# A fused vision block of tokens, retention and routed experts: residual copy, low halves and order tables

### Which function is being tuned?

```python
h = concat([cls, patches(x) @ W + b], 1) + pos_embed      # 197 rows of 192
h = concat([h, txt], 1)                                   # 229 rows
...
u = layernorm(h)
Q, K = xpos(u @ Wq), xpos(u @ Wk)                         # 6 heads of 128
scores = Q @ K^T * 128**-0.5 * decay_mask
o = groupnorm(scores @ (u @ Wv))                          # per image and head, over 64 x 229
h = h + (o * silu(u @ Wg)) @ Wo
...
u = layernorm(h)
w, idx = gate(u)              # softmax, best 2 of 4 groups of 2 experts, best 2 experts
y = expert_ffn(u)             # 8 experts: swiglu((u@W1+B1) * (u@W3+B3)) @ W2 + B2
h = h + sum(w * y[idx]) + shared_ffn(u)
```

### Which lines change?

- A new step `copy` on ScalarE copies the embedded rows `hid` to `hid2`, and `add_attn` adds to `hid2`; so `hid` is free for the next pair's `tokens` before `attn_out`. `embed` and `attn_out` write banks 2 and 3 of `psF` in place of `psA`.
- `turn_2`, `low_2`, `lo_1`, `norm_2`, `hi_2`, `lo_2`, `scaled.5`, `rstd_2` and some others are marked `.late`: they are put in the next turn's order, for the pair before.
- Low halves: all high parts are stored negated, TensorE adds the negated high part to the bank with a matmul by the identity (`low_1`, `low_2`, `x_low`), and ScalarE rounds the bank out (`lo_1`, `lo_2`, `x_lo`). VectorE's subtractions go.
- The scaling of both layer norms goes from VectorE to ScalarE, with the mean's product on GpSimd.
- The sums of the group norm are accumulated by ScalarE while it copies the retained rows (`Square` and `Identity` over half a bank each), in place of VectorE's statistics.
- The ranking for the gate compares differences with signed tiny constants: three steps where there were four, twice.
- All five order tables are rewritten.

```diff
 
 TENSOR = in_order("""
-    up.0  project.0  project.1  up.1  project.2  project.3  g_turn.0  project.4  x_in.0  project.5  project.6
-    project.7  project.8  up.2  project.9  down.0  project.10  project.11  project.12  project.13  score.0.0  up.3
-    score.0.1  score.1.0  project.14  score.1.1  project.15  score.2.0  mix.0.0  g_turn.1  score.2.1  mix.0.1  pos
-    score.3.0  down.1  score.3.1  score.4.0  mix.1.0  mix.1.1  score.4.1  score.5.0  score.5.1  mix.2.0  gate_in.0
-    mix.2.1  g_turn.2  gate_in.1  down.2  gate_in.2  g_turn.3  x_in.1  head_sums  embed.0  up.4  down.3  up.5
-    attn_out.0  attn_out.1  embed.1  g_turn.4  g_turn.5  down.4  down.5  turn_2  turn_1
+    project.0  project.1  turn_2.late  project.2  project.3  low_2.late  project.4  project.5  up.0  project.6
+    project.7  up.1  project.8  project.9  project.10  project.11  project.12  project.13  score.0.0  g_turn.0
+    score.0.1  score.1.0  x_in.0  score.1.1  project.14  x_low.0  score.2.0  project.15  up.2  mix.0.0  g_turn.1
+    score.2.1  mix.0.1  down.0  up.3  score.3.0  score.3.1  mix.1.0  down.1  g_turn.2  score.4.0  mix.1.1  pos
+    score.4.1  score.5.0  down.2  score.5.1  gate_in.0  g_turn.3  mix.2.0  mix.2.1  x_in.1  gate_in.1  head_sums
+    x_low.1  gate_in.2  up.4  embed.0  embed.1  g_turn.4  up.5  attn_out.0  attn_out.1  down.3  turn_1  down.4
+    g_turn.5  low_1  down.5
 """)
 
 
 SCALAR = in_order("""
-    half.0  logits.0  change.0  change.1  logits.1  tanh.0  half.1  change.2  g_copy.0  exp  change.3  change.4
-    x_hi.0  change.5  change.6  change.7  half.2  change.8  change.9  value.0  value.1  change.10  change.11  value.2
-    tanh.1  value.3  half.3  g_copy.1  retained.0  tanh.2  retained.1  tanh.3  gate_tanh.0  retained.2  g_copy.2
-    gate_tanh.1  scaled.2  gate_tanh.2  g_copy.3  x_hi.1  scale_b.0  scale_a.0  scale_a.1  scale_b.1  scale_b.2
-    half.4  scale_a.2  scaled.3  half.5  tanh.4  tanh.5  g_copy.4  g_copy.5  scaled.4  scaled.5  hi_2  hi_1
+    lo_1.late  norm_2.late  change.0  scaled.5.late  change.1  hi_2.late  change.2  change.3  lo_2.late  change.4
+    change.5  half.0  logits.0  change.6  change.7  logits.1  half.1  change.8  change.9  tanh.0  exp  value.0
+    value.1  change.10  g_copy.0  change.11  x_hi.0  x_lo.0  tanh.1  value.2  value.3  half.2  g_copy.1  retained.0
+    half.3  tanh.2  g_copy.2  retained.1  tanh.3  scaled.2  copy  g_copy.3  retained.2  x_hi.1  x_lo.1  half.4
+    scale_a.0  gate_tanh.0  gate_tanh.1  scale_b.0  scale_b.1  scale_a.1  tanh.4  scale_b.2  scale_a.2  gate_tanh.2
+    g_copy.4  half.5  norm_1  tanh.5  scaled.3  hi_1  scaled.4  g_copy.5
 """)
 
 
 PICKS_ALL = 27
-PICKS = 44
+LAST_PICK = 43
+PICK_NUMBERS = [k for k in range(LAST_PICK + 1) if k not in (10, 16)]
+PICKS = len(PICK_NUMBERS)
+TINY = -float(2.0 ** -126)
 ONE_BITS = 0x3F800000
 VECTOR = in_order("""
-    prod.0  pick.0  clip_e.0  clip_o.0  lin.0  cos.0  cos.1  pick.1  sin.0  pick.2  glu.0  sin.1  cos.2  sin.2  prod.1
-    cos.3  sin.3  pick.3  pick.4  cos.4  clip_e.1  sin.4  x_lo.0  cos.5  cos.6  sin.5  pick.5  clip_o.1  pick.6  sin.6
-    cos.7  pick.7  sin.7  prod.2  cos.8  pick.8  cos.9  finish.0  pick.9  clip_e.2  pick.10  sin.8  sin.9  masked.0.0
-    lin.1  cos.10  masked.0.1  pick.11  cos.11  pick.12  pick.13  masked.1.0  pick.14  masked.1.1  pick.15  pick.16
-    glu.1  pick.17  prod.3  pick.18  clip_o.2  pick.19  masked.2.0  lin.2  masked.2.1  pick.20  masked.3.0  sin.10
-    row_stats.0  masked.3.1  clip_o.3  pick.21  sin.11  pick.22  clip_e.3  masked.4.0  lin.3  masked.4.1  masked.5.0
-    masked.5.1  pick.23  glu.2  fate.0  pick.24  pick.25  glu.3  pick.26  row_stats.1  finish.1  row_stats.2
-    gate_mul.0  moments.0  gate_mul.1  pick.27  moments.1  gate_mul.2  moments.2  pick.28  pick.29  variance.0
-    pick.30  variance.1  pick.31  variance.2  variance.3  x_lo.1  factors.0  pick.32  factors.1  factors.2  pick.33
-    fate.1  pick.34  prod.4  clip_e.4  pick.35  pick.36  prod.5  clip_e.5  clip_o.4  lin.4  clip_o.5  pick.37
-    add_attn.0  pick.38  glu.4  lin.5  add_attn.1  glu.5  stats_2  tokens  pick.39  stats_1  norm_2  pick.40  norm_1
-    lo_2  pick.41  pick.42  lo_1  pick.43
+    pick.38.late  pick.39.late  pick.40.late  pick.41.late  pick.42.late  cos.0  sin.0  cos.1  sin.1  pick.43.late
+    cos.2  sin.2  cos.3  sin.3  cos.4  pick.0  cos.5  prod.0  sin.4  clip_e.0  sin.5  clip_o.0  cos.6  pick.1  cos.7
+    sin.6  sin.7  lin.0  pick.2  cos.8  prod.1  cos.9  pick.3  glu.0  sin.8  sin.9  masked.0.0  pick.4  cos.10
+    masked.0.1  pick.5  clip_o.1  cos.11  masked.1.0  pick.6  clip_e.1  pick.7  sin.10  pick.8  lin.1  pick.9
+    masked.1.1  pick.11  fate.0  pick.12  glu.1  pick.13  sin.11  pick.14  pick.15  prod.2  pick.17  clip_o.2
+    clip_e.2  finish.0  masked.2.0  masked.2.1  lin.2  pick.18  masked.3.0  glu.2  pick.19  prod.3  masked.3.1
+    clip_e.3  finish.1  masked.4.0  pick.20  clip_o.3  pick.21  masked.4.1  lin.3  pick.22  pick.23  masked.5.0
+    pick.24  pick.25  glu.3  pick.26  masked.5.1  variance.0  variance.1  pick.27  pick.28  variance.2  factors.0
+    fate.1  factors.1  factors.2  prod.4  pick.29  clip_o.4  gate_mul.0  clip_e.4  lin.4  glu.4  tokens.0  gate_mul.1
+    pick.30  pick.31  gate_mul.2  pick.32  tokens.1  stats_1  prod.5  pick.33  add_attn.0  pick.34  clip_e.5  pick.35
+    add_attn.1  clip_o.5  pick.36  lin.5  stats_2  glu.5  pick.37
 """)
 
 GPSIMD = in_order("""
-    by_sin.0  by_sin.1  by_sin.2  by_sin.3  by_sin.4  by_sin.5  by_sin.6  by_sin.7  by_sin.8  by_sin.9  by_sin.10
-    by_sin.11  scatter.0  scatter.1  scatter.2  add.0  scatter.3  gn_rstd  add.1  gated.0  gated.1  gated.2  scatter.4
-    add.2  scatter.5  add.3  scatter.6  scatter.7  rstd_2  add.4  rstd_1  add.5  add.6
+    rstd_2.late  add.3.late  by_sin.0  by_sin.1  by_sin.2  by_sin.3  add.4.late  by_sin.4  by_sin.5  add.5.late
+    by_sin.6  by_sin.7  by_sin.8  by_sin.9  add.6.late  by_sin.10  by_sin.11  scatter.0  scatter.1  add.0  scatter.2
+    gn_rstd  add.1  scatter.3  scatter.4  gated.0  gated.1  gated.2  scatter.5  scatter.6  rstd_1  scatter.7  add.2
 """)
 SYNC = in_order("""
-    fetch.0  fetch.1  fetch.2  load  fetch.3  store.0  fetch.4  fetch.5  fetch.6  store.1  text
+    fetch.0  fetch.1  fetch.2  fetch.3  load  store.0  fetch.4  store.1  fetch.5  fetch.6  text
 """)
 
 
@@ -228,10 +234,28 @@
     return range(XROUND * a, min(XROUND * (a + 1), FLUSH_TILES if turn_is(p, FLUSH) else TILES))
 
 
+LATE = {step[:-1] for table in (TENSOR, SCALAR, VECTOR, GPSIMD, SYNC) for step in table if step[-1] == "late"}
+
+
+def unmarked(table):
+    return [step[:-1] if step[-1] == "late" else step for step in table]
+
+
+TENSOR, SCALAR, VECTOR = unmarked(TENSOR), unmarked(SCALAR), unmarked(VECTOR)
+GPSIMD, SYNC = unmarked(GPSIMD), unmarked(SYNC)
+
+
+def turn_of(step, u):
+
+    return u - 1 if step in LATE else u
+
+
 LAST_SHARED = [step[1] for step in TENSOR if step[0] == "up" and step[1] in SHARED_GROUPS][-1]
 GROUP_ORDER = [step[1] for step in TENSOR if step[0] == "up"]
 
-FLUSH_TENSOR = [("x_in", 0)] + flush_order([("up", 0), ("x_in", 0), ("g_turn", 1), ("down", 1)])
-FLUSH_SCALAR = [("x_hi", 0)] + flush_order([("half", 0), ("x_hi", 0), ("tanh", 0), ("g_copy", 1), ("scaled", 1)])
-FLUSH_VECTOR = [("x_lo", 0), ("fate", 0)] + flush_order([
-    ("prod", 0), ("clip_e", 0), ("clip_o", 0), ("lin", 0), ("x_lo", 0), ("fate", 0), ("glu", 0)])
+FLUSH_TENSOR = [("x_in", 0), ("x_low", 0)] + flush_order([("up", 0), ("x_in", 0), ("x_low", 0), ("g_turn", 1), ("down", 1)])
+FLUSH_SCALAR = [("x_hi", 0), ("x_lo", 0)] + flush_order([
+    ("half", 0), ("x_hi", 0), ("x_lo", 0), ("tanh", 0), ("g_copy", 1), ("scaled", 1)])
+FLUSH_VECTOR = [("fate", 0)] + flush_order([
+    ("prod", 0), ("clip_e", 0), ("clip_o", 0), ("lin", 0), ("fate", 0), ("glu", 0)])
 FLUSH_GPSIMD = [("add", j) for j in range(FLUSH_TILES)]
 FLUSH_SYNC = [("fill", e) for e in range(E)] + [("fetch", j) for j in range(FLUSH_TILES)]
 FLUSH_TURNED = [step for step in FLUSH_TENSOR if step[0] in ("x_in", "g_turn")]
@@ -301,14 +326,15 @@
         k = flush_uses.index(step)
         if k > 0:
             return FLUSH, flush_uses[k - 1]
-        return LAST, [item for item in uses if exists(LAST, *item)][-1]
-    k = uses.index(step)
...
             def rstd_1(p):
                 pool.wait_ge(s_ln1, nth(LN_OPS, p, LN_OPS - 1))
                 nc.gpsimd.tensor_tensor(rstd1[:, :], rstd1[:, :], neg_half[:, 0:CH], ALU.pow).then_inc(s_rstd1, 1)
+                pool.wait_ge(s_rstd1, nth(2, p, 0))
+                nc.gpsimd.tensor_tensor(mv1[:, :, 0], mv1[:, :, 0], rstd1[:, :], ALU.mult).then_inc(s_rstd1, 1)
...
@@ -839,11 +880,36 @@
                 act.wait_ge(s_x1T, nth(2, p, 0))
                 if later(p):
                     act.wait_ge(s_gproj, nth(HVC, p, -1))
-                nc.scalar.activation(x1A_hi[:, :], psA[:, 2, 0:TT], ACT.Copy).then_inc(s_x1hi, 1)
```

(231 more changed lines are left out.)

141 lines of the change are left out of this document (65 added, 76 removed).

### Where does the old version spend its time?

The page is one execution under the profiler, slowest core; times in us unless marked ns, Lnnn a source line. Parts: engine busy times, 40 slices in busy tenths (PEclk is TensorE's granted clock), DMA queues, the critical chain, the costliest instruction groups (busy, mean ns, idle before and its releaser), DMA issues. The chain is left out here.

```text
span 2734.3 us, 49937 instructions
## 1 busy us (share of the span) xinstructions
PE 2271.6 (83%) x12626; PEld 2008.4 (73%) x12626; DVE 1917.1 (70%) x5964; ACT 1234.1 (45%) x2672; POOL 1289.2 (47%) x1091
## 2 busy tenths in 40 slices
PE   1779888888888888888898888888898888887464
PEld 1668777777787777777787787777787777776353
DVE  4567777777777777777777777777777777776331
ACT  2334445444455445444455444444455445443132
POOL 0234455544544455554544455544544455554223
PEclk6889999999999999999999999999999999998576
DMA  5301222222122222222122222222122222211222
GB/s 148 90 18 51 47 52 56 54 56 55 31 50 51 52 46 56 54 56 55 33 48 51 51 46 56 54 56 55 32 49 51 52 46 56 54 39 38 52 48 28
DMA packets 162209, 141.54 MB, mean 52 GB/s; under 512 B 20756, under 2 KB 155349, under 8 KB 162166
## 3 DMA queue, kind: packets, MB, share of 16 engines
q1 hardware_dynamic: 114310, 89.95, 11.8%
q0 software_dynamic: 47856, 51.08, 11.1%
HBM read 78.66 MB, written 66.01 MB: 53 GB/s over the span
## 5 line engine op out<-in xcount | busy, mean ns | idle before, releaser
L760 POOL TENSOR_TENSOR swap<-swap,rot_tab 128x458 f32<-128x458 f32 x384 | 440.3, 1183 | 370.1 <-ACT swap L855 365.2
L802 POOL DMA_INDIRECT out<-hb,tile_id x217 | 352.6, 1625 | 383.0 <-DMA out<-hb,tile_id 246.2
L791 POOL DMA_INDIRECT slots<-x2row,index x254 | 250.5, 986 | 500.0 <-DVE heads L1333 383.4
L1106 DVE TENSOR_TENSOR qk<-qk,swap 128x458 f32<-128x458 f32 x384 | 274.3, 721 | 36.9 <-POOL swap L760 33.0
L1099 DVE TENSOR_TENSOR qk<-psA,rot_tab 128x458 f32<-128x458 f32 x384 | 239.9, 631 | 62.3 <-ACT swap L855 59.6
L854 ACT ACTIVATE swap<-psA 64x458 f32<-64x458 f32 x384 | 211.8, 552 | 157.3 <-DVE qk L1106 118.2
L1482 PE MATMUL psA<-w_tok,patch 128*128 128x192 f32 (+1 forms) x1536 | 264.7, 329 | 12.5 <-DMA patch<-in_patches 12.5
L1482 PEld LDWEIGHTS psA<-w_tok,patch 128*128 128x128 f32 (+1 forms) x1536 | 250.1, 178 | 12.5 <-issue 12.5
L1444 PE MATMUL psA<-x1A_hi,wA_hi 128*128 128x458 f32 x480 | 203.9, 425 | 39.3 <-DMA w_o<-in_w_o 32.6
L1378 DVE TENSOR_TENSOR hb<-psF,hb 128x384 f32<-128x384 f32 x202 | 105.6, 523 | 186.3 <-ACT hb L932 148.1
L1531 PE MATMUL psA<-qk 128*128 128x229 f32 x768 | 224.5, 374 | 1.9
(11 more groups left out here) (229 smaller groups left out, 5966.2 us busy)
## 6 DMA issues: line engine op xcount, KB each, us to landing
patch<-in_patches SPq DMA_DIRECT2D x32, 1176.0 KB, 6.3
xt<-slots SPq DMA_DIRECT2D x245, 100.5 KB, 5.1
out<-hid SPq DMA_DIRECT2D x64, 96.0 KB
out<-hid SPq DMA_DIRECT2D x64, 75.8 KB
slots<-x2row,index POOLq DMA_INDIRECT x254
slots<-in_c_fill SPq DMA_DIRECT2D x36, 100.5 KB, 2.5
out<-hb,tile_id POOLq DMA_INDIRECT x217, 3.7
hid<-in_txt SPq DMA_DIRECT2D x64, 24.0 KB
```

The lines of the kernel that those rows point to most:

```text
L760: nc.gpsimd.tensor_tensor(s, s, rot_tab[:, k:k + 1, :].to_broadcast([P, 2, T]), ALU.mult).then_inc(s_sin, 1)
L791: nc.gpsimd.indirect_dma_start(slots, bass.IndirectOffsetOnAxis(ap=index[:, slot, c:c + 1], axis=0), x2row[:, c, :], None).then_inc(s_scat ...
L802: nc.gpsimd.indirect_dma_start(out_rows, bass.IndirectOffsetOnAxis(ap=tokens_of[:, j:j + 1], axis=0), hb[:, buffer_of(p, g), j % 2, :], No ...
L1106: nc.vector.tensor_tensor(qk[:, n, :], qk[:, n, :], swap[:, n % 2, :], ALU.add).then_inc(s_rot, 1)
```

### How long did it take before?

| | before |
|---|---|
| time, median of 3 | 2737.72 us (2737.16 to 2738.69) |
| profiled execution: time, span | 2736.07 us, 2734.3 us |
| TensorE matmul busy | 2271.6 us (83%) |
| VectorE busy | 1917.1 us (70%) |
| ScalarE busy | 1234.1 us (45%) |
| GpSimd busy | 1289.2 us (47%) |
| a turn: from `embed.1` at 1203.44 us to `embed.1` at 1278.78 us | 75.3 us |

### What was expected?

TensorE was taken to bound the 75.3 us turn. Terms of -4 (idle), -1.5 (clock), +1.7 (added matmuls) and +0.8 (ScalarE) gave -3.0 us a turn, -93 us over 31 turns: 2645 us, between 2570 and 2730 us.

### Faster or slower?

The edit saved 3.8% of the run time.

The changed kernel takes 2633.7 us (median; 2627.8 to 2637.4) where the kernel before takes 2738.2 us in the same session: a ratio of 0.9616, 95% interval 0.9597 to 0.9634, or 104 us less. The forecast was 2645 us.

A forecast was written before the change was run, and what follows sets the result against it.

The forecast's parts named there:

- Idle time: At a turn's end, before the next projections: about 4 us of TensorE's 5.7 us without a matmul would go.
- 0.8 us for ScalarE: At the turn's start: charge of 0.8 us a turn, as ScalarE must also feed the rotations of twelve projections.
- The clock: Around the turn's end: about 10 us of 24.7 us at the lower level; fewer gaps give back 1.5 us.
- The added matmuls: On TensorE: eight correcting matmuls a turn, 0.17 us each and some wider, cost about 1.7 us a turn.
- correcting round trips: In the flush: added passes TensorE, ScalarE, TensorE, ScalarE, offset by a lighter VectorE; no net change.
- The work moved off VectorE: Over a turn: VectorE loses some 10 us, ScalarE gains about as much, most of it hidden.
- The strongest way to the other side: At the turn's start: ScalarE delays projections and scores, 4 us a turn lost, clock not recovered; about 2790 us; slower 12%.

### Why was the prediction right?

**The main cause.** The kernel became faster, from 2738.2 to 2633.7 us, by its new order: the embedding and both layer norms no longer stand in a row between the output projection and the next pair's first projection. With the new order kept, and the low halves and both norms' scaling put back on VectorE, the kernel took 2601.7 us, a ratio of 0.9487 (0.9465 to 0.9509) to the kernel before. VectorE was busy for 1824.6 us in it, 5% less than before the change. That kernel keeps the parts that the order needs (the copy of the residual, the other banks) and smaller parts of the change: the group norm's sums on ScalarE, the mean's product on GpSimd, the shorter ranking and the shortened transposes. None of these was tried by itself. That it is the norms' place in the order, and not one of the other shifts in the tables, is read from the trace: TensorE's waits before both norms' transposes and for the attention's gated rows fell from 130 to 49 us, and in the 24.7 us before the first projection the time at the lower clock fell from 10.0 to 0.5 us a turn.

**Idle time.** The prediction took off 4 us a turn before the first projection, and put 0.8 us for ScalarE at the turn's start, together -3.2 us. Over the 31 turns the idle time before the first projection fell by 3.3 us, from 6.1 to 2.8. In the 40 us behind it it rose by 1.1 us, from 1.7 to 2.8, where the second norm's chain now runs. The rest of the turn gave 0.7 us. In all it is -2.9 us a turn.

**The clock.** The prediction gave 1.5 us a turn for some 10 us at the lower clock. By the trace's records of the granted clock, a turn had 10.8 us at 1.2 GHz and has 2.3 us now. In one turn of the kernel before, TensorE waited 0.98 us and then 1.44 us for the two norms' rows, until 1212.0 and 1215.4 us, and the granted clock there was 0.50 (window in us; busy us and instructions of PE, PEld, DVE, ACT, POOL; clock; share of DMA; GB/s):

```profile
1212.50:1217.50 5.00, 3.56 (x16) 2.85 (x16) 3.03 (x9) 2.29 (x5) 3.05 (x3) 0.50 0.82 203
```

What the 8.5 us were worth is seen in matmul busy time. In the turns it hardly moved (2096.9 and 2089.7 us), although eight matmuls a turn were added. With the low halves on VectorE in good places, and so without those eight, it is 2032.0 us. So the better clock, together with shorter transposes, saved some 2.1 us a turn. That is an estimate, since that kernel has other waits and 4.6 us a turn at the lower clock. The Trainium skill (page TensorE: Matmul & The Clock Gate, section What's actually happening) also has two levels, set by how busy the engine was recently. The traces agree on the levels, 1.0 and 0.5 being the only granted ones.

**The added matmuls.** They were priced at 1.7 us a turn, from 0.17 us each and some wider. By the same two kernels they kept TensorE busy for 57.7 us more in the turns, 1.9 us a turn, so the price was right. The turn without them was only 1.3 us shorter, since TensorE was idle for 0.6 us a turn more there (209 and 192 us in the turns). In the flush nothing was to change, as a lighter VectorE would offset the correcting round trips: it took 240.9 us before and 241.4 us after, and 235.2 us with the low halves on VectorE.

**The work moved off VectorE.** It was called mostly hidden on both sides, and was. VectorE fell from 1917 to 1584 us and ScalarE rose from 1234 to 1590 us. Adding 24 unused statistics a turn to VectorE (196 us busy) left the time at 2638.2 us. But the forecast counted this work as nearly free and said nothing on where it stands in a queue. That was the larger quantity: with the low halves put back on VectorE, one order gave 2775.2 us and another 2588.7 us. In the slower one TensorE waited 4.3 us a turn for the second norm's low half, although VectorE was only 62% busy.

**The strongest way to the other side**, 4 us a turn lost because ScalarE holds up projections and scores, did not come. ScalarE stands at 60%, and the idle time behind the first projections grew by 1.1 us a turn, which is the most that can be put down to it there.

**What the sum hid.** -3.0 us a turn was forecast and -3.15 measured. By terms that is -2.9 for -3.2 of idle time, about -2.1 for -1.5 of clock, and +1.9 for +1.7 of added matmuls. No term was off by more than 0.7 us, and some of these errors cancelled; that the sum was met to 0.15 us is luck.

**What stays open.** Putting the second norm's chain back before the projections took 2838.1 us, the embedding back behind the output projection 3043.9 us, and both chains back 3217.7 us. All are above the kernel before, so these runs show that the changed kernel depends on the two moves, not how the 104 us divide between them. In each of them a new wait came from the neighbours' order (for the last scaling on ScalarE, or for gated rows that nothing covered any more). The kernel before with the low halves' move alone, or with the late norm alone, was not tried. The kernel with both the low halves and the norms' scaling on VectorE is 13 us slower than the one with the low halves alone there. The intervals of their ratios just touch (up to 0.9466, and from 0.9465), so it is likely but not settled that the scaling's move to ScalarE pays.

### What carries over to other kernels?

When engines run fixed queues, ask of every piece of work which wait of the busiest engine it ends, and not which engine has room: 6 us a turn more on an engine that is 60% busy cost 4 us in all, while a few steps' difference in place cost 187 us. Before a cheap step is moved to another engine, try it earlier in the queue where it is. And when one move of a tuned order is undone, read the waits before its price: the neighbours' order was made for it. Here two such runs lost 204 and 410 us, where the whole change had gained 104.
